# A vision transformer layer on eight cores: value products in fp32 by 32-column heads, scores of two heads alternated

**Profiler page.** How to read it: one execution, slowest core, us unless ns; L and a number is a source line. 1 busy time by engine, 2 the same in 40 slices (tenths; PEclk the granted TensorE clock), 3 DMA queues, 4 the chain that set the end, 5 groups by cost and what they waited for, 6 DMA issues and landing times.

```text
span 447.2 us, 7967 instructions; the slowest of 8 cores (441.3 to 447.2 us)
## 1 busy us (share of the span) xinstructions
PE 404.5 (90%) x2550; PEld 358.8 (80%) x2550; DVE 297.5 (67%) x982; ACT 234.0 (52%) x758; POOL 265.9 (59%) x313
## 2 busy tenths in 40 slices
PE   8687998999997879999989699999998988978797
PEld 6586887888896769988988589889887767977696
DVE  0569897568887966778679857776879963235140
ACT  1235676567756737774456568665365853022100
POOL 4212887656655637997746459987455799213430
PEclk9779897569997868999999689999999979989999
DMA  7972221000000006200000036000000540000630
GB/s 202 314 248 55 55 56 28 27 2 0 2 1 1 1 1 164 54 2 1 1 1 1 2 86 158 1 2 1 1 2 1 136 109 1 0 3 0 158 86 27
DMA packets 13721, 22.28 MB, mean 50 GB/s; under 512 B 2376, under 2 KB 10668, under 8 KB 13424
## 3 DMA queue, kind: packets, MB, share of 16 engines
q1 hardware_dynamic: 13680, 21.78, 18.7%
HBM read 10.94 MB, written 1.20 MB: 27 GB/s over the span
## 4 chain that ended last, share of the span: by engine, by line
PE 68%; DVE 15%; ACT 6%; POOL 5%; issue 3%; DMA 2%; SPq 1%; ACTq 0%; DVEq 0%; POOLq 0%
PE bank L1189 15%; PE bank L1350 11%; PE bank L1270 9%; PE bank L1253 8%; PE bank L1198 6%; PE bank L1241 5%; DVE bank L967 5%; PE bank L1290 3%; PE bank L1366 3%; PE bank L1242 3%; ACT xn L692 3%; POOL probs_tl L628 2%; DVE neg_max L977 2%; PE bank L1179 2%; POOL rstd L557 1%
## 5 line engine op out<-in xcount | busy, mean ns | idle before, releaser
L967 DVE SCALAR_TENSOR_TENSOR bank<-masks,v_raw,bank 98x140 f32<-98x140 uint8 (+2 forms) x576 | 150.6, 337 | 23.5 <-PE bank L1242 23.5
L628 POOL TENSOR_TENSOR probs_tl<-probs_t,probs_th 98x392 fp32r<-98x392 f32 x96 | 98.8, 1030 | 32.9 <-ACT probs_t L769 29.0
L745 ACT ACTIVATE probs<-bank,neg_max 98x196 f32<-98x196 f32 x192 | 80.6, 432 | 19.9 <-DVE neg_max L977 19.5
L624 POOL TENSOR_TENSOR probs_th<-probs_t,one 98x392 fp32r<-98x392 f32 x48 | 40.4, 841 | 64.5 <-ACT probs_t L769 64.5
L1189 PE MATMUL bank<-x2t,w_fc 128*128 128x392 f32 (+1 forms) x280 | 67.8, 388 | 7.5 <-DVE xt L918 5.4
L1350 PE MATMUL bank<-w_out,hid 128*98 128x192 f32 (+1 forms) x336 | 64.5, 340 | 0.9 <-DVE o L985 0.9
L769 ACT COPY probs_t<-bank 98x392 f32<-98x392 f32 x96 | 47.2, 491 | 32.2 <-PE bank L1253 30.6
L1189 PEld LDWEIGHTS bank<-x2t,w_fc 128*128 128x128 f32 (+1 forms) x280 | 54.0, 210 | 9.2 <-DVE xt L918 5.8
L1350 PEld LDWEIGHTS bank<-w_out,hid 128*98 128x98 f32 (+1 forms) x336 | 53.7, 170 | 6.9 <-issue 5.0
L1253 PE MATMUL bank<-ident,probs 98*98 98x98 f32 x384 | 55.8, 272 | 1.2 <-ACT probs_t L769 1.0
L977 DVE TENSOR_REDUCE neg_max<-bank 98x2 f32<-98x392 f32 x96 | 54.4, 567 | 3.3
(11 more groups left out here) (111 smaller groups left out, 598.8 us busy)
## 6 DMA issues: line engine op xcount, KB each, us to landing
late_gates<-comb_t SPq DMA_DIRECT2D x28, 196.0 KB, 3.4
x<-in_x SPq DMA_DIRECT2D x16, 294.0 KB, 3.8
late_gates<-comb_t SPq DMA_DIRECT2D x24, 98.0 KB, 3.2
hid<-in_w_fc SPq DMA_DIRECT2D x1, 1792.0 KB, 13.3
w_out<-in_w_out SPq DMA_DIRECT2D x1, 1344.0 KB
out<-x SPq DMA_DIRECT2D x8, 147.0 KB
w_tok<-comb_t SPq DMA_DIRECT2D x4, 196.0 KB, 2.8
w_tok<-comb_t SPq DMA_DIRECT2D x8, 98.0 KB, 2.6
```

The lines of the kernel that those rows point to most:

```text
L628: pool.tensor_tensor(probs_tl[:, U % 2, jt, :], probs_t[:, jt, :], plain(probs_th[:, U % 2, jt, :]), ALU.subtract).then_inc(probs_low_read ...
L745: last = nc.scalar.activation(probs[:, U % PROB_BUFS, e, half, :], scores[0:HALF, half * TOKENS:(half + 1) * TOKENS], ACT.Exp, bias=neg_ma ...
L967: nc.vector.scalar_tensor_tensor(out=sc, in0=masks[:, half, m, lo:hi], scalar=diff[:, 2 * img + half, of:of + 1], in1=sc, op0=ALU.mult, op ...
```

**Timings so far.**

| what | value |
|---|---|
| time, median of 3 | 447.15 us (446.24 to 449.04) |
| the profiled execution's own time | 450.18 us |
| its span, slowest core | 447.2 us (cores 441.3 to 447.2) |
| TensorE matmul busy | 404.5 us (90%) |
| VectorE busy | 297.5 us (67%) |
| GpSimd busy | 265.9 us (59%) |
| ScalarE busy | 234.0 us (52%) |
| granted TensorE clock of the cores, mean | 0.908 to 0.935 |

**Reference program.**

```python
tokens = einsum('npd,hd->nph', patchify(x), W) + b            # 64 x 196 x 192
h = tokens
# attention on layernorm(h): 12 heads of 16, 196 tokens
attn = einsum('bhid,bhjd->bhij', q * hd ** -0.5, k)
lookup = einsum('bhid,dm->bhim', q * hd ** -0.5, rpe_w)
bias = take_along_axis(lookup, rp_bucket, axis=3)             # buckets by distance
attn = softmax(attn + bias, axis=-1)
out = einsum('bhij,bhjd->bhid', attn, v)
h = h + out.reshape(B, N, C) @ proj_w.T + proj_b
# mixture of 8 experts (top 2) and a shared one, relu squared, on layernorm(h)
h = h + shared(x2) + sum(combine[:, e] * relu(x2 @ w1[e]) ** 2 @ w2[e])
```

**Modification.** The value products take the transposed probabilities as they are, in fp32, from four buffers, and run once for two units: four heads, each with weights of 32 columns (16 of values, 16 of ones) and its own 32 partitions of the output. The ones give the row sums along with the output, so the exponentials no longer accumulate; a product with a 0/1 matrix spreads the sums over the head's rows, and VectorE takes the reciprocal of all 392 columns of each of three groups a pair and multiplies. GpSimd no longer splits probabilities or values; the projection's bias comes through one of the ones rows. The scores of a unit's two heads are issued together, alternating, with four score banks instead of three; the output shares the ring of three banks. Two expert tiles of the third pair go from VectorE to ScalarE and GpSimd. The last shared tile uses all 128 rows.

```diff
-SCORES, PROBT, OUT = 3, 3, 4
-RING, WIDE_RING, WIDE_FROM = (5, 6, 7), (5, 6, 7, 2, 3, 4), ALL_UNITS + 3
+SCORES, PROBT = 4, 4
+RING, WIDE_RING, WIDE_FROM = (5, 6, 7), (5, 6, 7, 2, 3, 4), ALL_UNITS + 4
...
-INV_AT, INV_LAST_AT, PROJ_AT, X2T_AT, HIDDEN_AT, LOGITS_AT, COMB_AT = 0, 1, 3, 4, 5, 6, 7
+SUMS_AT, SUMS_LAST_AT, PROJ_AT, X2T_AT, HIDDEN_AT, LOGITS_AT, COMB_AT = 0, 2, 3, 4, 5, 6, 7
...
-VECTOR_TILES = ((), (), (10, 11), (3, 5, 7, 9, 10, 11))
+VECTOR_TILES = ((), (), (), (3, 5, 7, 9, 10, 11))
...
+    U = S - VALUE_LAG
+    if part and 0 <= U < ALL_UNITS and U % 2:
+        keys.append(("out", U // 2))
...
-        v_raw = sb("v_raw", [HALF, TILES, VD])
-        v = sb("v", [HALF, TILES, HEADS, 4 * SLOT], f32r)
+        diff = sb("diff", [HALF, TILES, HEADS * NEAR])
+        v = sb("v", [HALF, TILES, HEADS, SLOT])
+        zeros = sb("zeros", [1, 128])
         probs_rows = sb("probs", [128, PROB_BUFS, 2, 2, TOKENS])
         neg_max = sb("neg_max", [HALF, PROB_BUFS, 2, 2])
-        prob_sum = sb("prob_sum", [HALF, 2, TILES, HEADS])
-        inv_sum = sb("inv_sum", [HALF, TILES, HEADS])
-        probs_t = sb("probs_t", [HALF, 2, 2 * TOKENS])
-        probs_th = sb("probs_th", [HALF, 2, 2, 2 * TOKENS], f32r)
-        probs_tl = sb("probs_tl", [HALF, 2, 2, 2 * TOKENS], f32r)
-        o = sb("o", [128, GROUPS, PT])
-
-
+        probs_t = sb("probs_t", [HALF, SPREAD_BUFS, 2, 2 * TOKENS])
+        o = sb("o", [128, 2, GROUPS, PT])
...
+            pool.memset(zeros[:], 0.0).then_inc(constants_set, 1)
+
+            pool.memset(v[:], 1.0).then_inc(constants_set, 1)
+
+            pool.wait_ge(constants_set, 4)
...
-            def proj_bias(q):
-
-                pool.wait_ge(xn_ready[0], q + 1)
-                pool.wait_ge(late_w_in, 16 * len(late_loads))
-                pool.tensor_tensor(h[:, q], h[:, q], b_proj[:].to_broadcast([HALF, TILES, C]), ALU.add).then_inc(h_pb_ready, 1)
-
-            def v_low(q, b):
-
-                pool.wait_ge(v_high_in, 2 * q + b + 1)
-                for e in range(4):
-                    at = v[:, 2 * b:2 * b + 2, e::4, :]
-                    last = pool.tensor_tensor(
-                        at[:, :, :, e * SLOT + HD:(e + 1) * SLOT],
-                        v_raw[:, 2 * b:2 * b + 2, 0:C].rearrange("q t (g e d) -> q t g e d", e=4, d=HD)[:, :, :, e, :],
-                        plain(at[:, :, :, e * SLOT:e * SLOT + HD]), ALU.subtract)
-                last.then_inc(v_in, 1)
...
-            def low_probs(U, jt):
-
-                pool.wait_ge(probst_in, 2 * U + jt + 1)
-
-                if jt == 0 and U >= 2:
-                    pool.wait_ge(pv_done, U - 1)
-                if jt == 1:
-
-                    pool.tensor_tensor(probs_th[:, U % 2, jt, :], probs_t[:, jt, :],
-                                       one[:].to_broadcast([HALF, PT]), ALU.mult).then_inc(probs_high_ready, 1)
-
-                    pool.wait_ge(probs_high_ready, U + 1)
-                pool.tensor_tensor(probs_tl[:, U % 2, jt, :], probs_t[:, jt, :],
-                                   plain(probs_th[:, U % 2, jt, :]), ALU.subtract).then_inc(probs_low_ready, 1)
...
-                nc.scalar.copy(v_raw[:, 2 * b:2 * b + 2, :], source).then_inc(v_raw_in, 1)
-                for e in range(4):
-                    last = nc.scalar.copy(v[:, 2 * b:2 * b + 2, e::4, e * SLOT:e * SLOT + HD],
-                                          source[:, :, 0:C].rearrange("q t (g e d) -> q t g e d", e=4, d=HD)[:, :, :, e, :])
-                last.then_inc(v_high_in, 1)
+                nc.scalar.copy(diff[:, 2 * b:2 * b + 2, :], source[:, :, C:VD]).then_inc(diff_in, 1)
+                nc.scalar.copy(v[:, 2 * b:2 * b + 2, :, 0:HD],
+                               source[:, :, 0:C].rearrange("q t (n d) -> q t n d", d=HD)).then_inc(v_in, 1)
...
-                        bias=neg_max[:, U % PROB_BUFS, e, half:half + 1],
-                        accum_out=prob_sum[:, pair % 2, 2 * img + half, 2 * hp + e:2 * hp + e + 1])
+                        bias=neg_max[:, U % PROB_BUFS, e, half:half + 1])
...
-            def inv_widened(f):
-
-                act.wait_ge(inv_ready, f + 1)
-                if f:
-                    act.wait_ge(inv_spread, GROUPS * f)
-                nc.scalar.copy(inv_wide(f), inv_sum[:].unsqueeze(3).to_broadcast([HALF, TILES, HEADS, SLOT])).then_inc(inv_wide_in, 1)
-
             def probst_out(U, jt):
 
                 act.wait_ge(probst_ready, 2 * U + jt + 1)
-                if jt == 0:
-
-                    if U >= 2:
-                        act.wait_ge(pv_done, U - 1)
-                    nc.scalar.copy(probs_th[:, U % 2, jt, :], bank[PROBT][0:HALF, 0:PT])
-
-                if U >= 1:
-                    act.wait_ge(probs_low_ready, 2 * (U - 1) + jt + 1)
-                nc.scalar.copy(probs_t[:, jt, :], bank[PROBT][0:HALF, 0:PT]).then_inc(probst_in, 1)
+                if jt == 0 and U >= SPREAD_BUFS:
+                    act.wait_ge(pv_done, (U - SPREAD_BUFS) // 2 + 1)
+                nc.scalar.copy(probs_t[:, U % SPREAD_BUFS, jt, :], bank[PROBT][0:HALF, 0:PT]).then_inc(probst_in, 1)
 
             def o_out(U):
 
                 pair, img, hp = unit(U)
-                act.wait_ge(pv_done, U + 1)
-                if pair:
-                    act.wait_ge(proj_ready, 2 * pair)
-                nc.scalar.copy(o[:, hp // 2, img * TOKENS:(img + 1) * TOKENS], bank[OUT][:, 0:TOKENS]).then_inc(o_in, 1)
+                act.wait_ge(pv_done, U // 2 + 1)
+                if pair > 1:
+                    act.wait_ge(proj_ready, 2 * (pair - 1))
+                nc.scalar.copy(o[:, pair % 2, hp // 2, img * TOKENS:(img + 1) * TOKENS], at("out", U // 2)[:, 0:TOKENS]).then_inc(o_in, 1)
...
             def o_norm(f, g):
 
-                dve.wait_ge(inv_spread, GROUPS * f + g + 1)
-                dve.wait_ge(o_in, OGROUPS * f + GROUPS + g + 1)
-                nc.vector.tensor_tensor(o[:, g, :], at("inv", f, g)[:, 0:PT], o[:, g, :], ALU.mult).then_inc(o_normed, 1)
+                dve.wait_ge(sums_ready, GROUPS * f + g + 1)
+                sums, rows = at("sums", f, g)[:, 0:PT], o[:, f % 2, g, :]
+                nc.vector.reciprocal(sums, sums).then_inc(inverse_in, 1)
+                dve.wait_ge(inverse_in, GROUPS * f + g + 1)
+                nc.vector.tensor_tensor(rows, rows, sums, ALU.mult).then_inc(o_normed, 1)
...
-            def scores(U, e):
+            def scores(U):
 
                 pair, img, hp = unit(U)
-                to = taken("scores", 2 * U + e)
-                g, slot = divmod(2 * hp + e, 4)
+                to = [taken("scores", 2 * U + e) for e in range(2)]
+                g, slot = divmod(2 * hp, 4)
 
                 if img == 0:
                     pe.wait_ge(qk_in, 2 * GROUPS * pair + 2 * g + 2)
-                both = slice(slot * SLOT, (slot + 1) * SLOT)
+                both = [slice((slot + e) * SLOT, (slot + e + 1) * SLOT) for e in range(2)]
                 keys = slice(img * TOKENS, (img + 1) * TOKENS)
                 for half in range(2):
-                    part = to[0:HALF, half * TOKENS:(half + 1) * TOKENS]
                     rows = slice(img * TOKENS + half * HALF, img * TOKENS + (half + 1) * HALF)
-                    nc.tensor.matmul(part, queries[both, g, rows], k[both, 0, g, keys], start=True, stop=False)
-                    last = nc.tensor.matmul(part, queries[both, g, rows], k[both, 1, g, keys], start=False, stop=True)
+                    for part in range(2):
+                        for e in range(2):
+                            last = nc.tensor.matmul(to[e][0:HALF, half * TOKENS:(half + 1) * TOKENS], queries[both[e], g, rows],
+                                                    k[both[e], part, g, keys], start=part == 0, stop=part == 1)
                 last.then_inc(scores_ready, 1)
...
             def values(U):
 
-
                 pair, img, hp = unit(U)
-                pe.wait_ge(probs_low_ready, 2 * U + 2)
-
-                if hp == 0:
+                pe.wait_ge(probst_in, 2 * U + 2)
+
+                if hp == 1:
                     pe.wait_ge(v_in, 2 * pair + img + 1)
 
-                to = taken("out", U // 2) if hp % 2 == 0 else at("out", U // 2)
-                terms = [(e, jt, part) for e in range(2) for jt in range(2) for part in (probs_th, probs_tl)]
-                for i, (e, jt, part) in enumerate(terms):
-                    last = nc.tensor.matmul(to[:, 0:TOKENS], v[:, 2 * img + jt, 2 * hp + e, :],
-                                            part[:, U % 2, jt, e * TOKENS:(e + 1) * TOKENS],
-                                            start=hp % 2 == 0 and i == 0, stop=hp % 2 == 1 and i == len(terms) - 1)
+                to = taken("out", U // 2)
+                for jt in range(2):
+                    for n in range(4):
+                        last = nc.tensor.matmul(
+                            to[n * SLOT:(n + 1) * SLOT, 0:TOKENS], v[:, 2 * img + jt, 2 * hp - 2 + n, :],
```

(131 more changed lines are left out.)

40 lines of the change are left out of this document (10 added, 30 removed).

**Effect.** The edit saved 1.3% of the run time.

| what | before | after |
|---|---|---|
| time, median | 446.86 us (446.24 to 449.04) | 441.28 us (440.96 to 442.30) |
| ratio to before | | 0.9865 (95%: 0.9827 to 0.9903) |
| span of the slowest core | 447.2 us | 439.2 us (cores 427.6 to 439.2) |
| TensorE matmul busy | 404.5 us | 362.4 us |
| VectorE busy | 297.5 us | 319.5 us |

The account below looks back on a forecast made before the run. The prediction took TensorE to set the pace. From 447.2 us it took 24 us for a lighter TensorE, added 10 us for reciprocals and took 3 us for lighter waits: 430 us, range 407 to 450.

Parts of the forecast that it names:

- the reciprocals, charged with 10 us: VectorE, twelve reciprocals of 392 columns: 3.2 to 3.6 us each, 40 us in all, mostly hidden, 10 us added to the time.
- VectorE's free quarter: VectorE had a quarter of its time free, so most of the 40 us of reciprocals was expected to hide there.
- The nine reciprocals of the first three pairs: VectorE, reciprocals of the first three pairs: charged 2 us a pair because TensorE needs the next maxima in order.
- the three of the last pair: VectorE, reciprocals of the last pair: charged 4 us, as its tail has nothing to hide them.
- the later maxima: VectorE's reciprocals delay the next maxima, which TensorE needs in order; the reason given for charging the first three pairs.
- Scores, forecast 20 us: TensorE, scores of two heads issued alternately: they overlap, taking 40% off 51 us over 96 heads, 20 us gained.
- Value products, forecast 8 us: TensorE, fp32 value products for two units: half overlap, 1.6 us where 1.94 us stood, a gain of 8 us.
- the forecast's own row: TensorE, ten records of L1350, five fp32 products of 192 columns: about 1.95 us of issue, taken as 0.37 us a product.
- The rival way to slower: TensorE's 32-column fp32 records don't overlap, costing 25 us; scores gain 12 only, reciprocals cost 15: 462 us; slower overall 0.11.
- What else was freed, forecast 3 us: Lighter waits elsewhere, with GpSimd's subtractions and copies and ScalarE's accumulator reads and casts gone: about 3 us returned.
- 4 us of new products: TensorE: the transposes of the inverse go and three fp32 products a pair come, 4 us added.

**Why the prediction had the direction right and the size wrong.**

**Main cause of the small gain.** The change takes 42 us off TensorE (404.5 to 362.4 us busy), and nearly all that it wins is paid back on VectorE, by the twelve reciprocals of 128x392. With them left out the kernel took 404.7 us, 0.9018 of the kernel before; with them it takes 441.3 us, 0.9865. They cost 36.6 us (38 us by the ratios, which compare on one chip) and leave 5.6 us of gain.

**The step that failed: the reciprocals, charged with 10 us.** The forecast took 3.2 to 3.6 us for one and 40 us for all. One took 2.61 us and all 31.3 us, less than that. What failed was the claim that VectorE's free quarter hides three quarters of it. That quarter was the mean of a kernel in which TensorE set the pace. Once TensorE is lighter, VectorE shares the pace: in the chain of work that ended last, TensorE's part fell from 68% to 42% and VectorE's rose from 15% to 42%, and from 180 to 240 us VectorE was busy 45.21 us before and 52.66 us after, against 50.58 us for TensorE. Biases and maxima of a unit take 4.2 us of VectorE without a gap, and every unit's exponentials, transposes and values wait for them. Where two reciprocals stand between the maxima of a unit's two heads, the distance from its first maximum to the next unit's was 10.4 us, and 5.1 us with the reciprocals left out. Nothing of such a piece is hidden. The nine reciprocals of the first three pairs, for which the forecast had 6 us, cost 26.1 us of span up to the last maximum, against 23.5 us of their own busy time; the three of the last pair, for which it had 4 us, cost 8.6 us behind it. With the second reciprocal moved behind the next head's maximum, so that no two were neighbours, the kernel took 442.1 us: the sum counts, not the burst.

The cost is even larger than the busy time, 36.6 against 31.3 us, because a slower clock comes on top. In one place of the trace TensorE waited 2.27 us for the multiplication that frees its bank, the granted clock went from 1.00 to 0.50, and ten records that had taken 1.79 us took 3.52. Over the whole kernel TensorE was busy for 362.4 us with the reciprocals and for 352.9 us without, on the same 2534 records; the medians of the dies show a clock of 0.898 and 0.896 with them and of 0.915 and 0.914 without. So about 9.5 of the 34.7 us of span are slower products, a loss that the forecast had no term for, and 25.2 us are TensorE standing idle (76.8 against 51.6 us). The clock alone can't be the cause, as the larger part is idle time.

The forecast saw only one way for the loss, the later maxima. Of TensorE's idle time 11.9 us were waits for exponentials (6.7 us without the reciprocals), but 10.8 us were waits for the multiplications behind the reciprocals, which free TensorE's bank or finish its operand, and 7.4 us for additions that VectorE does later in its program; of these two kinds nothing was left without the reciprocals. A kernel that shortens only one of these ways wasn't built.

**Why a reciprocal is so dear.** 98x48 took 0.44 us and 128x392 2.61 us, so 6.3 ns for each further column ((2.61 - 0.44) / 344); the multiplication over the same 392 columns took 0.56 us. The kernel before inverted 48 columns a pair, one for each row sum, and the kernel after inverts 1176 a pair, each sum copied to 32 partitions. The Trainium skill ("VectorE: DVE Perf Modes", First, the fixed hardware budget) says that a reciprocal is an iterative division with a repeat count of 8. The trace agrees that it is dearer than one multiplication: 2.61 us against 0.56 us, a factor of 4.7, for the same shape; it doesn't show the divider. The small reciprocal reads SBUF and the large one PSUM, so the 6.3 ns hold for this pair only; two that both stand in SBUF, 98x32 in 0.353 us and 98x48 in 0.445 us, give 5.8 ns a column.

**Scores, forecast 20 us: right in kind, and the size is in part luck.** The forecast took the two heads' products to overlap by 40% and all of that to count. They overlap by half: eight products of two heads cost 0.54 us, as much as four of one head did. With the two heads' scores issued apart again the kernel took 460.9 us, 19.6 us more, while TensorE's busy time rose by 35 us, 30 us of it in the scores; so not all of it counted. With the reciprocals left out in both kernels the neighbouring scores were worth 13 us.

**Value products, forecast 8 us: too small.** The forecast expected that two records of one fp32 product, in the same columns, would break the overlap, and had 1.6 us for a set of two units. It measured 0.80 us, against 1.94 us before, so 1.14 us less in each of 24 sets, 27 us. The set took 0.82 us also when the two products of each head, in the same columns, stood next to each other. (By the forecast's own row, five products in 1.95 us, a product is 0.39 us and not 0.37; that changes little.) The Trainium skill ("TensorE: Matmul & The Clock Gate", Part 3, Packing small matmuls) says that products in different 32-column blocks run concurrently; the trace agrees, with sixteen records in 0.80 us. The rival way to slower, no overlap at all, is refuted by the same rows. Its 462 us was also added up wrong: 25 us lost instead of 8 gained, scores 12 instead of 20 and reciprocals 15 instead of 10 are 46 us over the forecast's 430, so its terms give 476 us.

**What else was freed, forecast 3 us, with 4 us of new products against it.** With the scores apart and the reciprocals left out, the kernel took 0.9301 of the kernel before, 31 us less. That is the value products, the splits of GpSimd and ScalarE, the accumulator reads, the fourth score bank and the moved expert tiles together, and it leaves the inverse out; the forecast's terms for them come to 8 - 4 + 3 = 7 us. Most of it is TensorE: by the median of cores 4 to 7, the span of its profiled execution was 411.4 us against 442.8 before, 31 us less, and TensorE was busy for 374.0 us against 398.8, 25 us less; the other 6 us are fewer waits, where the forecast had 3. What the lighter GpSimd and ScalarE are worth by themselves was not measured.

**The account**, by ratios: values and splits -0.070, neighbouring scores -0.028, reciprocals +0.085, together -0.0135. They add up to the measured 0.9865 by construction, since each is taken with the edits before it in place. The forecast had -7, -20 and +10 us. Two terms missed in opposite directions, one by 24 us and one by 28 us, and the third, the scores, was worth 13 to 19 us. That the forecast came within 12 us of the time is therefore luck: had the value products and the rest been worth only the 7 us that it gave them, the account's terms would make the kernel about 4% slower than before.

**What to carry to other kernels.**

When a change makes the busiest engine lighter and another one heavier, don't charge the second with its old idle share: take its unavoidable work per unit (here 4.2 us of biases and maxima) and ask whether it becomes the pace. The waits that it causes can also lower the busiest engine's clock, which here made its products 9.5 us slower. A slow elementwise operation belongs where its operand is smallest: invert the row sums before they are copied to the rows of the output, not after. The kernel before does that, at 0.44 us a pair; the new value products with the inverse taken there were not built, so what they would save is not shown; leaving the reciprocals out altogether saved 36.6 us, which bounds it. Small products win from standing next to others in different rows or columns of the array, and their order among themselves made no difference here.

**What the runs showed of the hardware.**

- Sixteen fp32 records with 32-column weights in four column blocks took 0.80 us from start to next product, 0.20 us for four; both orders, by half and by head, gave 0.80 and 0.82 us.
- Eight score products of two heads took 0.54 us when they alternated and 0.55 us when all of one head's stood before the other's. With other work between the heads they took 0.53 us each.
- A reciprocal on VectorE took 6.3 ns for each further column, from 0.44 us for 48 columns (in SBUF) and 2.61 us for 392 (in PSUM); 32 and 48 columns in SBUF took 0.353 and 0.445 us, 5.8 ns a column.
- The same 2534 records kept TensorE busy for 352.9 us at clocks of 0.915 and 0.914 (median core of each die) and for 362.4 us at 0.898 and 0.896.
